# Attention units regrouped into segments of four key chunks, weight splits and head products moved ahead of the units

### What is the reference?

```python
q_hk = (hidden_q @ Wq.T).reshape(b, s, H, K)                    # H = 16 heads, s = 100 queries
q_big = jnp.einsum('bshk,hkq->bshq', q_hk, w_kc_q)
kv_rope = kv_c * cos[None] + _rotate_half(kv_c) * sin[None]     # 1444 keys, 64 wide
q_r = jnp.einsum('bshq,hqr->bhsr', q_big, W_qr)
k_r = jnp.einsum('bld,hdr->bhlr', kv_rope, W_kr)
scores = jnp.einsum('bhsr,bhlr->bhsl', q_r, k_r)
attn = jax.nn.softmax(scores, axis=-1)
ctx_c = jnp.einsum('bhsl,bld->bhsd', attn, kv_rope)
ctx_lat = jnp.einsum('bhsd,hkd->bshk', ctx_c, w_kc_kv)
out = ctx_lat.reshape(b, s, H * K) @ Wo.T
```

### Which lines change?

- The products for the maxima: before, both heads of a pair are multiplied with all 128 rows of the twice stored key (high and low half of the query against it). After, each product has 64 rows, the high half of the query alone; one head uses rows 0 to 63 and the other, out of `q_odd`, rows 64 to 127. They write different PSUM banks.
- Units are built from three segments of four chunks: chunk, chunk, extras and maxima, chunk, chunk, maxima, and then two value pairs. The unit's context is copied within the next unit. Feed-forward parts, key turning and norms sit at other places of the units.
- All 16 heads are prepared in the front (48 thirds, before 42). The last step of a head on VectorE (`lower_head`) is done one head later.
- The gate and up weights are split into high and low half on GpSimd in the rounds of the self attention (eight pieces, three operations each); before, on ScalarE and VectorE in the units. Their loads are cut into eight and stand between the loads of the head weights; before, behind all of them.
- The second copy of the queries' low part is made by a transfer; before, by VectorE. The reciprocal of the sums is taken in place in PSUM, and the normalised contexts have two buffers.
- More unread products in the opening (4, 2, 1 become 6, 6, 3); those in the front are kept.

```diff
-        PREP_EARLY = 3 * (HX - 2)
+        PREP_EARLY = 3 * HX
...
-        FILL_TURN, FILL_QUERY, FILL_MAX, FILL_ROW, FILL_CHUNK = 4, 2, 1, 4, 4
+        FILL_TURN, FILL_QUERY, FILL_MAX, FILL_ROW, FILL_CHUNK = 6, 6, 3, 4, 4
...
+        SEGMENTS = PAIRS // 2
+        FIRST, SECOND = {0: (0, 1), 1: (3, 4)}, {0: (1, 3), 1: (4, 6)}
+        ROTATE_SEGMENTS = range(2, 18, 2)
...
+        def unit_items(U):
+            items = []
+            for s in range(SEGMENTS):
+                n, g = U * NCH + 4 * s, U * PAIRS + 2 * s
+                items.append(("chunk", n, 0))
+                if s == 0 and U > 0:
+                    items.append(("context", U - 1, 0))
+                items.append(("chunk", n + 1, 0))
+                items += norms_of(U, s)
+                items += maxima_of(U + 1, *FIRST[s]) if s in FIRST else []
+                items += extras(U, s)
+                items += [("chunk", n + 2, 0), ("chunk", n + 3, 0)]
+                items += maxima_of(U + 1, *SECOND[s]) if s in SECOND else []
+                if s == SEGMENTS - 1:
+                    items += [("row", U + 1, 0)] if U + 1 < NU else []
+                    items += [("query", U + 2, 0)] if U + 2 < NU else []
+                items += [("pair", g, 0), ("pair", g + 1, 0)]
+                if U * SEGMENTS + s in ROTATE_SEGMENTS:
+                    items.append(("rotate", 0, HALF * 4 + ROTATE_SEGMENTS.index(U * SEGMENTS + s)))
             return items
...
-            prep = [("prep", n, 0) for n in range(PREP_EARLY, 3 * HX)]
-            items = ends[:1] + [("turn", 0, 0)] + late + prep[:1] + [("query", 0, 0)] + ends[1:] + prep[1:2]
-            for k in range(MAXIMA):
-                items += maxima_of(0, k, k + 1) + prep[2 + k:3 + k]
-            return items + [("row", 0, 0), ("query", 1, 0)] + [("chunk", 0, 0), ("chunk", 1, 0)]
+            items = ends[:1] + late[:1] + [("turn", 0, 0)] + late[1:] + [("query", 0, 0)]
+            items += maxima_of(0, 0, 2) + [("query", 1, 0)] + maxima_of(0, 2, MAXIMA)
+            return items + [("row", 0, 0)] + ends[1:]
...
-            for h in range(2, HX):
+            order = list(front_order())
+            ffn_done = order.index(("out_f0", SLOTS - 1))
+            early = 2 + sum(order.index(at) < ffn_done and n % 3 == 2 for at, n in PREPARE.items())
+            for h in range(2, early):
                 load_head(h)
-
             for j in (HALF - 1, SLOTS - 1):
                 need(sp, "out_f0", j)
-            for dst, src in late_loads:
+            for n, (dst, src) in enumerate(late_loads):
                 sp.dma_start(dst, src).then_inc(sem("late_weights"), 16)
+                if early + n < HX:
+                    load_head(early + n)
...
+                if what == "query":
+                    sp.wait_ge(sem("q_high"), i + 1)
+                    sp.dma_start(q_hm[i % 2][0:LAT, :], q_hl[i % 2][0:LAT, :]).then_inc(sem(f"q_again{i % 2}"), 16)
...
-                        for s in range(2):
-                            h = 2 * heads + s
-                            last = mm(out[0:T, s, 0:hi - lo], q_hl[i % 2][:, h * T:(h + 1) * T], keyT_hi[j][:, lo:hi])
+                        for s, q in enumerate((q_hl[i % 2][0:LAT, :], q_odd[i % 2][LAT:P, :])):
+                            last = mm(out[0:T, s, 0:hi - lo], q[:, heads * T:(heads + 1) * T],
+                                      keyT_hi[j][s * LAT:(s + 1) * LAT, lo:hi])
...
-                        V.reciprocal(drec[:], w[:, 0:HU]).then_inc(sem("dve_read"), 1)
+                        V.reciprocal(w[:, 0:HU], w[:, 0:HU]).then_inc(sem("vector_step"), 1)
...
+            def split_weights(n):
+                need(pool, "kT1_sb", SLOTS - 1)
+                pool.wait_ge(sem("late_weights"), 16 * len(late_loads))
+                high, low, w = split_piece(n)
+                G.tensor_scalar(w, w, WSCALE, 1.0, ALU.mult, ALU.mult).then_inc(sem("w_scaled"), 1)
+                pool.wait_ge(sem("w_scaled"), n + 1)
+                G.tensor_copy(high, w).then_inc(sem("w_high"), 1)
+                pool.wait_ge(sem("w_high"), n + 1)
+                G.tensor_tensor(low, w, high, ALU.subtract).then_inc(sem("w_split"), 1)
```

More of the change, by code:

```diff
@@ L281, in decoder_kernel @@
         prob = [prob_ring[:, i, :, :] for i in range(4)]
-        drec = sb("drec", [P, HU])
         psums_of = [score_room[:, 2 * i:2 * i + 2, :] for i in range(2)]
-        ctxn = [b[0][:].rearrange("p n c t -> p (n c t)") for b in (expq, reluq)]
+        ctxn = [[b[i][:].rearrange("p n c t -> p (n c t)") for b in (expq, reluq)] for i in range(2)]
         xTf = sb("xTf", [P, DC, 2 * T], F16)
@@ L346, in decoder_kernel @@
                         (w_norm, a["L1_attn_w_norm"].to_broadcast([T, D]))]
-        late_loads = [(w_f1g[:], a["L1_ffn_w_gate"].rearrange("(c p) e -> p c e", p=P)),
-                      (w_f1u, a["L1_ffn_w_up"].rearrange("(c p) e -> p c e", p=P)),
-                      (w_f1d[:], a["L1_ffn_w_down"].rearrange("(c p) e -> p c e", p=P))]
+        late_loads = [(dst[:, c, :], a[name][c * P:(c + 1) * P, :]) for dst, name in
+                      ((w_f1g, "L1_ffn_w_gate"), (w_f1u, "L1_ffn_w_up")) for c in range(DC)]
+        late_loads += [(w_f1d[:, c:c + 2, :], a["L1_ffn_w_down"][c * P:(c + 2) * P, :].rearrange("(c p) e -> p c e", p=P))
+                       for c in range(0, FC, 2)]
         ROTATE_AT = [FRONT[FRONT.index(first) + n] for first in (("x0", H0 // HPB - 1, "turn"), ("a1", 0, "turn"))
@@ L431, in decoder_kernel @@
         MAXIMA = UH // 2 * NPIECE
-        MAX_AT = (0, 1, 3, 4, MAXIMA, MAXIMA, MAXIMA)
         def maxima_of(U, lo, hi):
[L435 to L443, removed]
-            j, u = divmod(U, UNITS)
[L445 to L457, removed]
@@ L459, in unit_items @@
-        def unit_items(g):
-            U, p = divmod(g, PAIRS)
-            j, u = divmod(U, UNITS)
[L464 to L487, removed]
@@ new lines, in maxima_of, with extras @@
+            return [("max", U, k) for k in range(lo, hi)] if U < NU else []
+        SEGMENTS = PAIRS // 2
+        FIRST, SECOND = {0: (0, 1), 1: (3, 4)}, {0: (1, 3), 1: (4, 6)}
+        ROTATE_SEGMENTS = range(2, 18, 2)
+        def extras(U, s):
+            j, u = divmod(U, UNITS)
+            extra = []
+            if s == 2 and U >= 1:
+                extra.append(("sums", U - 1, 0))
+            if j > 0:
+                full = j < SLOTS - 1
+                if (u, s) == (1, 0):
+                    extra += [("out", j - 1, 0), ("ln5", j - 1, 0)]
+                if (u, s) == (1, 2):
+                    extra.append(("flip", j - 1, 0))
+                if full and u == 2 and s < 2:
+                    extra += [("gate", j - 1, s), ("up", j - 1, s)]
+                if full and (u, s) == (2, 2):
+                    extra += [("down", j - 1, 0), ("final", j - 1, 0)]
+            if j < SLOTS - 1:
+                if (u, s) in KEYS_AT:
+                    extra.append(("keys", j + 1, KEYS_AT.index((u, s))))
+                if (u, s) == (2, 1):
+                    extra.append(("turn", j + 1, 0))
+            return extra
@@ new lines, in decoder_kernel, with norms_of @@
+        KEYS_AT = ((1, 0), (1, 1), (2, 0))
+        def norms_of(U, s):
+            j, u = divmod(U, UNITS)
+            if (u, s) == (1, 1) and j > 0:
+                return [("ln5_end", j - 1, 0)]
+            if (u, s) == (3, 0) and 0 < j < SLOTS - 1:
+                return [("final_end", j - 1, 0)]
+            return []
+        def unit_items(U):
[17 more added lines that the diff above has]
+                    items.append(("rotate", 0, HALF * 4 + ROTATE_SEGMENTS.index(U * SEGMENTS + s)))
@@ L488, in unit_items @@
             return items
         SPLITS = 2 * DC * 2
-        SPLIT_AT = [u * PAIRS + p for u in range(UNITS) for p in (PAIRS - 2, PAIRS - 1)]
+        SPLIT_AT = {(("a1", n, "turn"), SLOTS - 1): n for n in range(SPLITS)}
         def split_piece(n):
@@ L505, in opening @@
             ends = [("front_end", j, 0) for j in range(SLOTS)]
[L506 to L510 removed]
+            items = ends[:1] + late[:1] + [("turn", 0, 0)] + late[1:] + [("query", 0, 0)]
+            items += maxima_of(0, 0, 2) + [("query", 1, 0)] + maxima_of(0, 2, MAXIMA)
+            return items + [("row", 0, 0)] + ends[1:]
         def tail():
             i, j = SLOTS - 2, SLOTS - 1
[L515 removed]
+            return [("context", NU - 1, 0), ("out_begin", j, 0), ("sums", NU - 1, 0), ("gate", i, 0), ("up", i, 0), ("out", j, 0), ("ln5", j, 0), ("gate", i, 1),
                     ("up", i, 1), ("ln5_end", j, 0), ("flip", j, 0), ("down", i, 0), ("gate", j, 0), ("final", i, 0),
@@ L518, in tail @@
                     ("final_end", j, 0)]
-        ITEMS = opening() + [x for g in range(NPAIR) for x in unit_items(g)] + tail()
+        ITEMS = opening() + [x for U in range(NU) for x in unit_items(U)] + tail()
         norm_order = [item for item in ITEMS if item[0] in XNORMS]
@@ L538, in released @@
```

(72 more changed lines are left out.)

6 lines of the change are left out of this document (removed).

### What does the profiler show before the change?

How to read it: one execution, slowest core, us unless ns; L and a number is a source line. 1 busy time by engine, 2 the same in 40 slices (tenths; PEclk the granted TensorE clock), 3 DMA queues, 4 the chain that set the end, 5 groups by cost and what they waited for, 6 DMA issues and landing times.

```text
span 530.9 us, 10693 instructions; the slowest of 8 cores (526.1 to 530.9 us)
## 1 busy us (share of the span) xinstructions
PE 483.3 (91%) x4138; PEld 346.0 (65%) x4138; DVE 339.5 (64%) x655; ACT 231.1 (44%) x638; POOL 257.2 (48%) x253
## 2 busy tenths in 40 slices
PE   3989899897999999888999889999999999999995
PEld 2956568785777676655556556776667766666574
DVE  1486857467558677864678777658767587576142
ACT  1723443124445565323545564445544355354411
POOL 9055501124394430010787786519756277586601
PEclk9999999999999999986999999999999999999998
DMA  7960000002112221370000000000000000000000
GB/s 209 289 156 1 2 1 1 0 3 70 36 36 70 70 71 50 93 238 0 1 2 11 5 2 1 1 8 17 1 0 2 5 19 1 1 2 2 2 1 15
DMA packets 13756, 19.86 MB, mean 37 GB/s; under 512 B 2523, under 2 KB 9976, under 8 KB 13578
## 3 DMA queue, kind: packets, MB, share of 16 engines
q1 hardware_dynamic: 13706, 19.18, 12.7%
HBM read 18.20 MB, written 0.41 MB: 35 GB/s over the span
## 4 chain that ended last, share of the span: by engine, by line
PE 69%; DVE 11%; ACT 10%; issue 5%; POOL 2%; DMA 1%; SPq 0%; ACTq 0%; DVEq 0%; POOLq 0%
PE psum L634 66%; ACT prob_ring L1025 3%; ACT probsT L1025 2%; PE psum L732 2%; DMA a_bo<-in_L_attn_bo 1%; ACT parts L1025 1%; DVE xf_tok L1251 1%; DVE q_hl L1482 1%; DVE pmax L1491 1%; PE psum L674 1%; ACT q_hl L1025 1%; DVE stat L1243 1%; ACT out_w L1025 1%; PE psum L846 1%; DVE kblock L1426 0%
## 5 line engine op out<-in xcount | busy, mean ns | idle before, releaser
L1025 ACT ACTIVATE prob_ring<-psum 120x400 f32<-120x400 f32 (+2 forms) x224 | 100.7, 467 | 156.9 <-PE psum L634 155.2
L1645 POOL TENSOR_TENSOR scores<-scores,prob_ring 120x800 f32<-120x800 f32 x63 | 120.0, 1905 | 28.0 <-ACT prob_ring L1025 23.3
L1491 DVE TENSOR_REDUCE pmax<-psum 100x2 f32<-100x960 f32 (+1 forms) x96 | 108.0, 1156 | 25.6 <-PE psum L634 25.5
L634 PE MATMUL psum<-prob_ring,ctx_tok 120*64 120x200 f32 (+1 forms) x768 | 75.6, 339 | 0.0
L634 PE MATMUL psum<-q_hl,hid 128*120 128x400 f16 (+1 forms) x192 | 67.7, 352 | 6.9 <-ACT prob_ring L1025 2.3
L634 PEld LDWEIGHTS psum<-prob_ring,ctx_tok 120*64 120x64 f32 (+1 forms) x768 | 50.8, 136 | 20.9 <-issue 7.6
L634 PE MATMUL psum<-hid,q_hl 128*100 128x480 f16 (+1 forms) x192 | 56.8, 377 | 6.5 <-DVE pmax L1491 2.0
L634 PEld LDWEIGHTS psum<-q_hl,hid 128*120 128x120 f16 (+1 forms) x192 | 25.2, 131 | 40.0 <-ACT prob_ring L1025 20.3
L1645 POOL TENSOR_TENSOR scores<-prob_ring 121x800 f32<-121x800 f32 x16 | 30.1, 1884 | 43.7 <-ACT prob_ring L1025 43.4
L634 PE MATMUL psum<-q_hm,kblock 65*121 65x400 f16 (+1 forms) x144 | 48.0, 334 | 0.0
L634 PE MATMUL psum<-ones,ident_b 128*128 128x256 bf16 x296 | 43.3, 281 | 0.0
(11 more groups left out here) (187 smaller groups left out, 872.9 us busy)
## 6 DMA issues: line engine op xcount, KB each, us to landing
prob_ring<-in_head_w SPq DMA_DIRECT2D x16, 288.0 KB, 3.1
f_W<-in_L_ffn_W SPq DMA_DIRECT2D x2, 1024.0 KB, 11.1
prob_ring<-in_head_w SPq DMA_DIRECT2D x16, 96.0 KB, 3.2
ctx_tok<-in_ctx SPq DMA_DIRECT2D x4, 360.0 KB
a_weights<-in_a_weights SPq DMA_DIRECT2D x1, 1024.0 KB
prob_ring<-in_head_w SPq DMA_DIRECT2D x16, 64.0 KB, 3.2
f_W<-in_L_ffn_w_gate SPq DMA_DIRECT2D x1, 1024.0 KB, 7.7
a_weights<-in_L_ffn_w_up SPq DMA_DIRECT2D x1, 1024.0 KB, 10.6
```

Of the source, the lines that this page charges most:

```text
L634: return nc.tensor.matmul(out, lhsT, rhs, start=start, stop=stop)
L1025: return nc.scalar.activation(out, in_, func, **kw)
L1491: V.tensor_reduce(pmax[:, 2 * heads:2 * heads + 2, piece:piece + 1], w[0:T, :, 0:chunk_at((piece + 1) * CPIECE) - chunk_at(piece * CPIECE) ...
L1645: G.tensor_tensor(psums[0:K, :, :], old[0:K, :, :], prob[g % 4][0:K, :, :], ALU.add)\
```

### How long did it take before?

| | before |
|---|---|
| median of 3 executions | 529.81 us (529.32 to 532.3) |
| the profiled execution: time | 532.67 us |
| its span on the slowest core (5) | 530.9 us |
| spans of the 8 cores | 526.1 to 530.9 us |
| granted TensorE clock, mean of core 5 / of core 3 | 0.984 / 0.998 |
| busy: PE, DVE, POOL, ACT | 91%, 64%, 48%, 44% |
| chain that ended last: PE, DVE, ACT | 69%, 11%, 10% |
| granted clock of core 5, 230 to 240 us / 240 to 260 us | 0.69 / 0.81 |

### What was predicted before the run?

The prediction took the units to be bound by TensorE, with short waits for ScalarE's exponentials. It summed 529.8 - 14 (units) - 8 (opening) + 3 (front) = 511 us, with a range from 500 to 524 us.

### Faster or slower?

The kernel now needs 4.2% more time.

The changed kernel took 553.21 us as the median of four executions (552.68 to 553.56), the kernel before 531.03 us beside it (529.32 to 532.3). The ratio is 1.0419, with a 95% interval from 1.0371 to 1.0468: slower, where 511 us had been forecast.

A forecast was written before the change was run, and what follows sets the result against it.

The forecast's parts named there:

- The opening gives 8 us.: From first query to first chunk: 20.0 us would fall to some 12, as VectorE's six maxima and most head products go.
- The maxima on row halves give 0.9 us in each unit, 14 us in all.: Units' maxima on TensorE: overlapping row halves save 1.2 us per unit, 0.9 after waits for exponentials, over 15 units.
- The new order of the units gives nothing.: In the units: the new order by itself was counted as nothing.
- The front pays 3 us.: Ahead of the units: six more thirds of heads cost about 2 us, GpSimd's 24 split operations 1 us.
- Strongest way to the other side, 548 us: GpSimd stands at the first split for all eight loads.: Front grows 26 us from late key blocks, row halves don't overlap, only the opening's 8 us return; slower overall had 0.08.

### Why was the prediction wrong?

**The main cause.** The time was lost ahead of the units, to TensorE's clock, which fell to half after short waits in the self attention: on the slowest core the first query came 37.3 us later than before, where the front had been forecast to grow by 3 us. Two parts of the change make such waits. One is the deferral of each head's low half on VectorE by one head: TensorE's second third of the next head overwrites the PSUM bank that the low half is read from, and waited 0.65 to 1.97 us for it. With the deferral alone put into the kernel before it took 546.4 us (ratio 1.031, 1.026 to 1.036). The other is the wait of GpSimd's first weight split for all eight late loads: 16.1 us, and 4.1 us of it reached TensorE. With the splits waiting only for the gate and up weights that they read, the changed kernel went from 553.2 to 542.8 us; with the deferral taken back as well it took 522.0 us. So with both taken back the change is a gain: ratio 0.984 (0.980 to 0.988). What the wait for the loads costs without the deferral was not run, so the loss can't be shared out between the two for certain.

How waits of 1 to 4 us cost 15 to 20: on the slowest core of the changed kernel the granted clock was 0.50 from 180 to 250 us, and on a core that got it back at about 200 us the first chunk came 17.8 us earlier and the end 18.0 us earlier. With TensorE fed 40 unread products in place of the 4.1 us wait, the clock stayed at 1.0 there, and the time was 546.4 us, 6.8 us less than without them. The Trainium skill, "TensorE: Matmul & The Clock Gate", section "What's actually happening", says that TensorE's gated clock takes one of two levels, 1.2 or 2.4 GHz, by how busy the engine has lately been; this trace agrees on the levels (0.50 and 1.00 in long stretches).

**Step by step.**

- *"The opening gives 8 us."* Its length went from 20.0 us to 13.3 us on the slowest cores, 6.7 us less, near the 12 us that it was to take. But the 20.0 us came from a core whose clock was 0.69 and 0.81 in the opening; on another core of the same run, at full clock, the opening before was 244.05 - 228.75 = 15.3 us. So only 2 us belong to what was changed in the opening, and the rest to the clock.
- *"The maxima on row halves give 0.9 us in each unit, 14 us in all."* This failed. With the row halves alone put into the kernel before it took 533.7 us (ratio 1.004, 1.002 to 1.007). The halves overlap, but the changes to and from them eat the gain: a pair took 0.60 us from neighbour to neighbour, against 0.58 us at full height where scores follow and 0.67 us where value products follow. On cores that kept their clock in the units these were some 0.9 us shorter in all. That the kernel was slower even so goes with the clock: from 240 to 250 us it was below 0.9 on six of eight cores in the place of two, and two cores lost it within the units. The sixteen value products from which the overlap was taken stand in one row and share such a change. The Trainium skill, "TensorE: Matmul & The Clock Gate", section "The mechanism", says that the engine pulls a weight load ahead of products in flight when it goes to other rows of the array or to the background weight buffer. The trace agrees for products of full height (a load at 381.26 us for the product at 381.43 us) and not at the change to row halves, where load and product start together (379.07 us).
- *"The new order of the units gives nothing."* The units gave 11.0 us (242.1 to 231.1 us from unit 0's to unit 15's row of maxima), and so came near the forecast 14 us by another way, which is luck. About 0.9 us of it is the row halves'. Four units behind the first, where the splits had been strewn in on ScalarE and VectorE, went from 61.1 to 55.3 us; plain units stayed at 13.7 us. How much of the rest is the order and how much the splits' leaving was not isolated.
- *"The front pays 3 us."* This is the step that turned the sign. It cost 37.3 us on the slowest core (first query at 265.8 us against 228.5). With both waits taken back, the first query came at 230.3 us on an undisturbed core against 228.7 us before, a cost of about 1.5 us, so the work was sized well enough. What the step left out is the order: it costed the operations moved and not whom they make wait. The deferral of the low half stood in the list of changes and had no term at all. Nor had the clock, though the rows of the kernel before already showed it falling in the opening.
- *"Strongest way to the other side, 548 us: GpSimd stands at the first split for all eight loads."* This happened, 16.1 us long. But its price was put on the splits' own 26 us, and moving all splits behind the last key block changed nothing more (542.3 against 542.8 us). The clock carried the larger part of the price. That 548 lies near the measured 553.2 us is luck, and the outcome had been given too small a chance.

On cores that kept their clock the terms add up. Before, core 6 (mean clock 0.996) had a span of 526.4 us; less 11.0 in the units and 2.0 in the opening, and 1.5 more for the front, that is 514.9 us, and with both waits removed core 4 (mean clock 1.000) had 515.3 us. The slowest core of that run, core 1, had 520.1 us, with its first chunk 4.7 us behind that of core 4 and a lower clock (0.84 and 0.50) in the 20 us from 210 us on.

### What carries over to other kernels?

In a stretch where TensorE is fed by other engines in turn, ask of every operation that is moved or deferred which product waits for it, and price a new wait of a microsecond there by the time until the clock comes back, should it fall, and not by the wait's own length. A wait on a shared semaphore count takes in loads that the waiter doesn't read: give loads with different readers different semaphores. Compare the cores of one profile before any instruction: equal work with unequal spans and clocks says where to look, and warns that a stretch of the slowest core may hold a clock loss in the length that one means to save.

### What did the hardware show that was not expected?

- The length of one wait doesn't settle whether the clock falls. With all splits moved behind the last key block, TensorE waited 0.94 us for a head's low half on core 0 (until 186.84 us) and on core 1 (until 185.87 us). From 190 to 200 us core 0 had a granted clock of 0.50 and core 1 had 1.00. In the kernel before, the same wait of 2.3 us for `xf_tok` at 223 us was followed by no fall on core 6 (1.00 from 220 to 230 us) and by one on core 1 (0.83). What else decides was not found.
- What a fall costs depends on the stretch that it meets. In the kernel before, core 6 had 0.83 from 120 to 130 us, behind a wait of 2.3 us, and 1.00 in the next ten. In the changed kernel the clock stayed at 0.50 for 70 us on core 3, though TensorE was 98% busy. Cores with the same program had it back for good at different times, and so ended at 533, 542 and 551 us. The slowest sets the time.
- Two products on the two row halves start together and last 0.40 us each, but a lone pair between full-height products gains nothing: 0.60 us against 0.58 us. Ahead of column halves it gains 0.07 us (0.60 against 0.67 us).
